# One 32-byte row of coefficients, joined factor loads and six ring slots in the opening of a fused FFN kernel

## What was changed

The eight coefficients are loaded as one contiguous row of 32 bytes, on ScalarE's DMA queue, instead of as a 128-row column of repeated single numbers on SyncE's queue. On chip VectorE repeats each number 16 times along the row, one matmul against a single 1.0 turns the row into a column in PSUM, and VectorE copies it to SBUF. The two low-rank factors of one half come as one transfer of 1024 columns from an array in which the host has put them side by side, with one semaphore in place of two. The first scaled factor's hi part is made by VectorE instead of ScalarE. The ring of raw slots grows from 4 to 6, at addresses that hold finished blocks of M only later; the pieces are assigned to slots anew, F01 comes ahead of W0, and the waits in front of the loads follow. TensorE first opens four of the first half's products with their hi*hi matmul and then closes them with the two others; it has 9 warm-up matmuls in place of 11, with the turning matmul behind the fifth. VectorE's order of sums and lo parts in the opening differs.

```diff
--- before.py
+++ after.py
@@ -31,13 +31,13 @@
 LANG_BIAS = 5.0
 SCALING = 2.0
 BELOW = -3.0e38
-RAW = 4
-WARM_UP = 11
+RAW = 6
+WARM_UP = (5, 4)
 KB = 1024
 
 
-PIECES = [("F00", 0), ("W0", 1), ("F01", 2), ("F02", 3), ("F03", 0), ("W1", 1), ("W2", 2),
-          ("F10", 3), ("F11", 0), ("F12", 1), ("F13", 2),
+PIECES = [("F00", 0), ("F01", 2), ("W0", 1), ("F02", 3), ("F03", 4), ("W1", 5), ("W2", 0),
+          ("F10", 1), ("F11", 2), ("F12", 3), ("F13", 4),
           ("W3", 0), ("W4", 1), ("W5", 0), ("W6", 1), ("W7", 0), ("W8", 1)]
 
 W_ROWS = [0, 4, 1, 5, 2, 6, 3, 8, 7]
@@ -95,7 +95,7 @@
 RIGHT = {"P1": B11, "P2": B21, "P3": B22, "P4": "T4", "P5": "T1", "P6": "T2", "P7": "T3"}
 
 
-def adaln_ffn(nc, xt, xn, ids, w_blocks, wr, a, lora_a, lora_b, ffn_w, bias, lora_weights, out):
+def adaln_ffn(nc, xt, xn, ids, w_blocks, wr, a, lora_ab, ffn_w, bias, lora_weights, out):
     f32, f32r, i32 = mybir.dt.float32, mybir.dt.float32r, mybir.dt.int32
     ALU = mybir.AluOpType
     ACT = mybir.ActivationFunctionType
@@ -118,6 +118,8 @@
         ident = sb("ident", [P, P])
         gh = sb("gh", [P, SUBS, ER])
         coef = sb("coef", [P, 1])
+        coef_raw = sb("coef_raw", [1, E])
+        coef_wide = sb("coef_wide", [1, ER])
         ids_raw = sb("ids_raw", [P, ROWS // P], i32)
         ids_rank = sb("ids_rank", [P, ROWS // P])
         rank = sb("rank", [P, ROWS // P, E])
@@ -166,7 +168,7 @@
                 "S1": 144, "S3": 148, "S4": 152}
         x_op = {k: at(f"x_{k}", kb, [P, 2, KH, P], f32r) for k, kb in X_AT.items()}
 
-        raw = [at(f"raw{s}", 184 + 4 * s, [P, 1024]) for s in range(RAW)]
+        raw = [at(f"raw{s}", 184 + 4 * s if s < 4 else 68 + 4 * s, [P, 1024]) for s in range(RAW)]
         x_raw = {k: at(f"raw_{k}", 184 + 2 * i, [P, HALF]) for i, k in enumerate(A_KINDS)}
         bf = at("bf", 192, [P, NH, 2, HALF], f32r)
 
@@ -178,6 +180,7 @@
         af_hi, af_lo = at("af_hi", 40, [P, D], f32r), at("af_lo", 44, [P, D], f32r)
         bf_hi, bf_lo = at("bf_hi", 48, [P, D], f32r), at("bf_lo", 52, [P, D], f32r)
         AF_STAGE, BF_STAGE = [0, 2], [1, 3]
+        COEF_BANK, WARM_BANK = 0, 7
         halves = [slice(h * HALF, (h + 1) * HALF) for h in range(NH)]
         s_raw = {k: at(f"raw_{k}", kb, [P, HALF]) for k, kb in (("S1", 176), ("S2", 178), ("S3", 124.5), ("S4", 116.5))}
 
@@ -190,15 +193,17 @@
         A_BANK, B_BANK, C_BANK = 0, 1, 2
 
         raw_loaded = [sem(f"raw_loaded{s}") for s in range(RAW)]
-        af_loaded = [sem(f"af_loaded{h}") for h in range(NH)]
-        bf_loaded = [sem(f"bf_loaded{h}") for h in range(NH)]
-        coef_loaded, aw_loaded = sem("coef_loaded"), sem("aw_loaded")
+        ab_loaded = [sem(f"ab_loaded{h}") for h in range(NH)]
+        coef_loaded, coef_spread, coef_turned, coef_ready = (sem(n) for n in ("coef_loaded", "coef_spread", "coef_turned",
+                                                                                 "coef_ready"))
+        aw_loaded = sem("aw_loaded")
         ids_loaded, bias_loaded = sem("ids_loaded"), sem("bias_loaded")
         x_loaded = {k: sem(f"x_loaded_{k}") for k in A_KINDS}
         nat_loaded = [sem(f"nat_loaded{b}") for b in range(2)]
         stored = [sem(f"stored{b}") for b in range(2)]
         af_hi_done, af_lo_done = sem("af_hi_done"), sem("af_lo_done")
-        bf_hi_done, bf_lo_done = sem("bf_hi_done"), sem("bf_lo_done")
+        bf_hi_done = [sem(f"bf_hi_done{h}") for h in range(NH)]
+        bf_lo_done = sem("bf_lo_done")
         ft_product, ft_added, ft_hi_done = sem("ft_product"), sem("ft_added"), sem("ft_hi_done")
         ft0_even_lo, ft0_odd_lo, ft1_lo = sem("ft0_even_lo"), sem("ft0_odd_lo"), sem("ft1_lo")
         w_hi_done, w_lo_done, w_front_lo = sem("w_hi_done"), sem("w_lo_done"), sem("w_front_lo")
@@ -237,17 +242,13 @@
             dram |= {f"F{h}{q}": ffn_w[h, q] for h in range(NH) for q in range(KD // 2)}
 
             def load_low_rank(h):
-                sp.dma_start(lora[:, AF_STAGE[h], :], lora_a[:, halves[h]]).then_inc(af_loaded[h], 16)
-                sp.dma_start(lora[:, BF_STAGE[h], :], lora_b[:, halves[h]]).then_inc(bf_loaded[h], 16)
-                if h == 0:
-                    sp.dma_start(coef[:, :], lora_weights.rearrange("(e a) -> e a", a=1)
-                                 .unsqueeze(1).to_broadcast([E, R, 1])).then_inc(coef_loaded, 16)
-
-
-            ended = {"F03": [(ft0_even_lo, 1), (ft0_odd_lo, 1)], "W1": [(w_lo_done, 1), (w_front_lo, 1)],
-                     "W2": [(ft0_even_lo, 2), (ft0_odd_lo, 2)], "F10": [(ft0_even_lo, 3), (ft0_odd_lo, 3)],
-                     "F11": [(ft0_even_lo, 4), (ft0_odd_lo, 4)], "F12": [(w_lo_done, 2), (w_front_lo, 2)],
-                     "F13": [(w_lo_done, 3)], "W3": [(ft1_lo, 4)], "W4": [(ft1_lo, 6)],
+                stage = lora[:, AF_STAGE[h]:BF_STAGE[h] + 1, :].rearrange("p n o -> p (n o)")
+                sp.dma_start(stage, lora_ab[h]).then_inc(ab_loaded[h], 16)
+
+
+            ended = {"W2": [(ft0_even_lo, 1), (ft0_odd_lo, 1)], "F10": [(w_lo_done, 1), (w_front_lo, 1)],
+                     "F11": [(ft0_even_lo, 2), (ft0_odd_lo, 2)], "F12": [(ft0_even_lo, 3), (ft0_odd_lo, 3)],
+                     "F13": [(ft0_even_lo, 4), (ft0_odd_lo, 4)], "W3": [(w_lo_done, 3)], "W4": [(ft1_lo, 2)],
                      "W5": [(w_lo_done, 4)], "W6": [(w_lo_done, 5)], "W7": [(w_lo_done, 6)], "W8": [(w_lo_done, 7)]}
             load_low_rank(0)
             for name, slot in PIECES:
@@ -323,14 +324,14 @@
         @block.scalar
         def _(act):
             def hi_af(h):
-                act.wait_ge(af_loaded[h], 16)
+                act.wait_ge(ab_loaded[h], 16)
                 nc.scalar.activation(af_hi[:, halves[h]], lora[:, AF_STAGE[h], :], ACT.Copy).then_inc(af_hi_done, 1)
 
             def hi_bf(h):
-                act.wait_ge(coef_loaded, 16)
-                act.wait_ge(bf_loaded[h], 16)
+                act.wait_ge(coef_ready, 1)
+                act.wait_ge(ab_loaded[h], 16)
                 nc.scalar.activation(bf_hi[:, halves[h]], lora[:, BF_STAGE[h], :], ACT.Copy, scale=coef[:, 0:1])\
-                  .then_inc(bf_hi_done, 1)
+                  .then_inc(bf_hi_done[h], 1)
 
             def hi_ft(h, *chunks):
                 for c in chunks:
@@ -409,8 +410,9 @@
                     act.wait_ge(c_done[12], q - 1)
                 nc.scalar.activation(c, bias_row[:, halves[1]], ACT.Copy).then_inc(c_set, 1)
 
+
+            act.dma_start(coef_raw[:, :], lora_weights.rearrange("(a e) -> a e", a=1)).then_inc(coef_loaded, 16)
             hi_af(0)
-            hi_bf(0)
             hi_af(1)
             hi_ft(0, 0, 1)
             hi_bf(1)
@@ -540,8 +542,23 @@
                 nc.vector.tensor_tensor(af_lo[:, halves[h]], lora[:, AF_STAGE[h], :],
                                         af_hi[:, halves[h]].bitcast(f32), sub).then_inc(af_lo_done, 1)
 
+            def spread_coef():
+
+                dve.wait_ge(coef_loaded, 16)
+                nc.vector.tensor_scalar(coef_wide[:, :].rearrange("p (e r) -> p e r", r=R),
+                                        coef_raw[:, :].unsqueeze(2).to_broadcast([1, E, R]), 1.0, None, mult)\
+                  .then_inc(coef_spread, 1)
+                dve.wait_ge(coef_turned, 1)
+                nc.vector.tensor_scalar(coef[:, :], ps[:, COEF_BANK, 0:1], 1.0, None, mult).then_inc(coef_ready, 1)
+
+            def hi_bf0():
+                dve.wait_ge(coef_ready, 1)
+                dve.wait_ge(ab_loaded[0], 16)
+                nc.vector.tensor_scalar(bf_hi[:, halves[0]], lora[:, BF_STAGE[0], :], coef[:, 0:1], None, mult)\
+                  .then_inc(bf_hi_done[0], 1)
+
             def lo_bf(h):
-                dve.wait_ge(bf_hi_done, h + 1)
+                dve.wait_ge(bf_hi_done[h], 1)
                 nc.vector.scalar_tensor_tensor(out=bf_lo[:, halves[h]], in0=lora[:, BF_STAGE[h], :],
                                                scalar=coef[:, 0:1], in1=bf_hi[:, halves[h]].bitcast(f32),
                                                op0=mult, op1=sub).then_inc(bf_lo_done, 1)
@@ -647,19 +664,20 @@
                 nc.vector.tensor_tensor(dst, (x_raw | s_raw)[kind][:, :], hi.bitcast(f32), sub)\
                   .then_inc(x_lo_done[kind], 1)
 
+            spread_coef()
+            hi_bf0()
             lo_af(0)
             lo_bf(0)
             add_ft(0, 0, 1)
             lo_af(1)
+            add_ft(0, 2, 3)
+            lo_bf(1)
+            lo_w_front(0)
             lo_ft0(1)
-            lo_bf(1)
-            add_ft(0, 2, 3)
-            lo_w_front(0)
-            add_ft(0, 4)
+            add_ft(0, 4, 5)
             lo_ft0(3)
-            add_ft(0, 5, 6)
+            add_ft(0, 6, 7)
             lo_ft0(5)
-            add_ft(0, 7)
             lo_ft0(7)
             lo_w_front(1)
             read_block(0)
@@ -871,21 +889,30 @@
 
         @block.tensor
         def _(pe):
+            def ft_open(h, c):
+
+                n = KD * h + c
```

(53 more changed lines are left out.)

## The program it belongs to

```python
# x: 2048 tokens x 1024; first layer (cond), eight experts of rank 16, two of them gated per token
base   = x @ W.T
logits = x @ Wr.T + 5 * one_hot(language_id)
gates  = softmax over the top two logits, zero elsewhere
cond   = base + 2 * sum_e gates[e] * (x @ A[e].T) @ B[e].T
# second layer (ffn), with a low-rank term of all eight experts
coef     = 2 * lora_weights                      # one number per expert
lora_out = sum_n (cond @ lora_A[n].T) @ (lora_B[n] * coef[n]).T
out      = x + cond @ ffn_W.T + bias + lora_out
```

## Where the time went without the edit

| what | before |
|---|---|
| median of 3 runs | 328.38 us (328.27 to 328.46) |
| the profiled execution's own time | 328.95 us |
| its span in the trace | 327.1 us |
| TensorE matmul busy | 320.6 us (98%) |
| TensorE weight loads | 268.8 us (82%) |
| VectorE | 184.1 us (56%) |
| ScalarE | 92.8 us (28%) |
| GpSimd | 37.0 us (11%) |
| granted TensorE clock | 1.00 of full speed |

### Its profile

How to read it: one execution, slowest core, us unless ns; L and a number is a source line. 1 busy time by engine, 2 the same in 40 slices (tenths; PEclk the granted TensorE clock), 3 DMA queues, 4 the chain that set the end, 5 groups by cost and what they waited for, 6 DMA issues and landing times.

```text
span 327.1 us, 4146 instructions
## 1 busy us (share of the span) xinstructions
PE 320.6 (98%) x1542; PEld 268.8 (82%) x1542; DVE 184.1 (56%) x415; ACT 92.8 (28%) x161; POOL 37.0 (11%) x27
## 2 busy tenths in 40 slices
PE   6999999999999999999999999999999999999996
PEld 5778888888888889988888898898898888888884
DVE  1956157264440398868917826835844863871621
ACT  3666143333240533323203301311221320320000
POOL 0678432022202000000000000000000000000000
PEclk9999999999999999999999999999999999999999
DMA  6784211012012534265064054144234315310012
GB/s 190 280 242 145 108 66 64 0 64 67 0 64 66 132 128 163 95 198 190 0 213 172 3 180 157 51 134 142 112 99 159 128 48 195 145 64 34 32 43 85
DMA packets 17083, 36.48 MB, mean 112 GB/s; under 512 B 2984, under 2 KB 4008, under 8 KB 17064
## 3 DMA queue, kind: packets, MB, share of 16 engines
q1 hardware_dynamic: 17064, 36.22, 33.2%
HBM read 27.83 MB, written 8.39 MB: 111 GB/s over the span
## 4 chain that ended last, share of the span: by engine, by line
PE 93%; DMA 2%; DVE 2%; ACT 1%; issue 1%; SPq 1%; POOL 0%; DVEq 0%
PE ps L965 47%; PE ps L914 10%; PE ps L912 10%; PE ps L909 9%; PE ps L954 9%; PE ps L976 2%; PE ps L975 2%; PE ps L974 2%; DMA lora<-in_lora_a 2%; ACT f_hi L338 1%; DVE raw L555 1%; DVE f_lo L560 1%; PE ps L985 1%; POOL f_lo L508 0%; PE ps L887 0%
## 5 line engine op out<-in xcount | busy, mean ns | idle before, releaser
L788 DVE TENSOR_TENSOR x_nat<-ps,x_nat 128x512 f32<-128x512 f32 x56 | 38.5, 691 | 72.3 <-PE ps L976 62.0
L965 PE MATMUL ps<-diff,x_S 128*128 128x512 f32 x288 | 68.6, 393 | 0.0
L965 PEld LDWEIGHTS ps<-diff,x_S 128*128 128x128 f32 x288 | 53.5, 188 | 10.9
L912 PE MATMUL ps<-f_lo,w_hi 128*128 128x512 f32 x144 | 56.3, 391 | 0.3 <-POOL f_lo L508 0.3
L909 PE MATMUL ps<-f_hi,w_lo 128*128 128x512 f32 x144 | 56.1, 390 | 0.1
L965 PE MATMUL ps<-direct,x_A 128*128 128x512 f32 x192 | 44.8, 389 | 0.0
L965 PEld LDWEIGHTS ps<-direct,x_A 128*128 128x128 f32 x192 | 36.0, 188 | 7.5
L914 PE MATMUL ps<-f_hi,w_hi 128*128 128x512 f32 x144 | 35.6, 389 | 0.0
L391 ACT ACTIVATE x_S<-raw_S 128x512 fp32r<-128x512 f32 x32 | 19.1, 628 | 56.9 <-PE ps L965 46.4
L912 PEld LDWEIGHTS ps<-f_lo,w_hi 128*128 128x128 f32 x144 | 27.0, 188 | 6.6 <-POOL f_lo L508 0.7
L909 PEld LDWEIGHTS ps<-f_hi,w_lo 128*128 128x128 f32 x144 | 27.0, 188 | 6.1 <-ACT f_hi L338 0.5
(11 more groups left out here) (93 smaller groups left out, 320.7 us busy)
## 6 DMA issues: line engine op xcount, KB each, us to landing
raw_A<-in_xt SPq DMA_DIRECT2D x32, 256.0 KB, 3.1
x_nat<-in_xn SPq DMA_DIRECT2D x16, 512.0 KB, 4.1
out_t<-x_nat SPq DMA_DIRECT2D x32, 256.0 KB, 2.1
raw<-in_w_blocks SPq DMA_DIRECT2D x9, 512.0 KB, 3.2
raw<-in_ffn_w SPq DMA_DIRECT2D x8, 512.0 KB, 5.3
lora<-in_lora_a SPq DMA_DIRECT2D x2, 256.0 KB, 4.4
lora<-in_lora_b SPq DMA_DIRECT2D x2, 256.0 KB, 4.5
bias_row<-in_bias SPq DMA_DIRECT2D x1, 512.0 KB, 4.0
```

What stands on the lines that cost most here:

```text
L788: nc.vector.tensor_tensor(quarter, ps[:, 3 * (q % 2) + bank, :], quarter, add).then_inc(done, 1)
L912: nc.tensor.matmul(dst, hi[:, c, :], f_lo[h][:, c, :], start=False, stop=False)
L965: ins = nc.tensor.matmul(dst, x[:, i, c, :], right(RIGHT[name], c, j), start=(first and n == 0), stop=(n == 3 * KH - 1), skip_group_check= ...
```

## Measured

New time over old: 1.0028, so close to no change.

The change made the kernel slower: 329.48 us median against 328.47 us before (8 runs each), a ratio of 1.0028 with a 95% interval of 1.0017 to 1.0039. The forecast was 2.6 us faster. The profiled execution after took 329.5 us, its median, with a span of 327.7 us; the profiled one of before took 328.95 us, 0.5 above its median, which is why the 0.6 us between the two spans is less than the 1.0 us between the medians.

A forecast was written before the change was run, and what follows sets the result against it. TensorE sets the end, so opening gains reach it: first product 1.8 us earlier plus 0.8 us of later waits gone make 2.6 us off 328.4, hence 325.8 us, range 324.9 to 327.4.

The forecast's parts named there:

- both factors would be on chip at about 4.4 us: Opening loads: 512 KB at the early slices' 250 GB/s, coefficients slightly sooner, both roundings done by 5.1 us.
- a gain of the opening reaches the end: Whole kernel: TensorE later issues without a gap and loads wait for finished work, so time saved early shortens the total.
- the first product would start at 5.2 us: Opening: the first low-rank product starts at about 5.2 us instead of 7.02, 1.8 us earlier.
- TensorE's pace was taken as 0.225 us throughout: TensorE: 0.225 us per matmul, from 178 matmuls in 40 us; 51 steps in the opening are 11.5 us.
- 0.8 us of 1.8 us of later waits would go: Between first product and first block's last split product (7.02 to 20.30 us before): 0.8 us of TensorE's waits vanish.
- the prediction's own measure: Opening: from the first low-rank product's start, 7.02 us before, to that of the first block's last split product, 20.30.
- VectorE's 4.89 busy microseconds of 5: Opening: VectorE is nearly full, and scaling moved onto it adds 0.7 us.
- the second half's factors are no longer late: Opening: second factors, 8.79 us before, arrive in time, helping remove VectorE's added 0.7 us and TensorE's later waits.
- the piece of ffn_w that no longer waits for a slot: Opening: the fourth weight piece needs no slot wait, helping remove VectorE's added 0.7 us and TensorE's later waits.
- The rival that was named: Opening: small row queues behind bulk loads, spread adds a round trip, first product about 8 us; 329.4 us, slower 0.07.

## Looking back

### Why the prediction was wrong

The measured outcome, 329.48 against 328.47 us, has one main cause: VectorE's new order of sums and subtractions puts three of its subtractions behind running GpSimd subtractions, which cost it waits of 1.1 us each against 0.9 and 0.5 before, and so the way from the first sum to the second block of the folded matrix M, where TensorE stops waiting for parts, grew from 14.24 to 14.83 us. (Counted from start to start of VectorE's instructions, the waits for GpSimd grew by 1.9 us; 1.2 us in which VectorE had stood idle until ScalarE's hi parts were there went in return, so about 0.7 is left.) With VectorE's order alone put back the kernel took 328.96 us, and that way was 14.12 us. With GpSimd's subtractions replaced by fills that read nothing it took 327.05 us, and no VectorE subtraction waited for GpSimd; the fills are also shorter than the subtractions, so not all of these 2.4 us are waits. The new order costs this where GpSimd begins first: with VectorE's new order kept and TensorE's order of the first products put back, VectorE began one subtraction 0.04 us ahead of GpSimd, had two such waits, and the way was 14.18 us. All this made a loss because the gain ahead of the first sum, which should have paid for it, did not come: the first sum started at 8.43 us, after 8.42 before.

Point by point:

- That both factors would be on chip at about 4.4 us, the coefficients sooner, and both rounded by 5.1, was right: 4.18, 1.93 and 5.26 us.
- That a gain of the opening reaches the end was right: in nine kernels the span ended 304.4 to 304.5 us after the second block's start.
- That the first product would start at 5.2 us and the opening so gain 1.8 us was the first step that failed. It started at 6.20, only 0.8 us sooner than before, held by the four warm-ups behind the turning matmul (2.08 us): with these left out it started at 5.30. And the 0.8 us were lost again before the first sum, since four products are opened before one is closed: from the first product to the first sum are 2.23 us, and before the change 1.40. With TensorE's order alone put back the first sum started at 7.36 us, 1.07 us sooner. The prediction took the start of the first product for the event that matters; it is the first finished product that VectorE waits for.
- TensorE's pace was taken as 0.225 us throughout. In the opening it is not: with the late warm-ups left out the first product started at 5.30 us, but at 0.43 us a matmul until 9.7, and the kernel took 329.68 us. In the changed kernel the warm-ups are broken at 3.95 us by the turning matmul, and its four opened products took 1.66 us, against 1.18 with the turn moved ahead of the warm-ups, where the kernel took 328.95 us.
- That 0.8 us of 1.8 us of later waits would go was the second step that failed, and has the wrong sign. In the prediction's own measure, from the first product's start to that of the last split product of the first block, the time grew by 1.5 us, from 13.28 to 14.75: 0.8 of it ahead of the first sum, as said, and 0.6 behind it. The prediction took VectorE's 4.89 busy microseconds of 5 for work, but 0.9 us of that stretch was already a wait for GpSimd, and the new order has 2.2 us of such waits between 12.1 and 15.6 us. "Busy" hid them.
- One reason given for these 0.8 us was that the second half's factors are no longer late. They came at 6.98 instead of 8.79 us, but were not used sooner: the first one's hi part was ready at 7.61, and VectorE, idle until 8.43, made the lo part only behind two sums, at 9.64 us against 9.71 before; TensorE stood 0.47 us for it. What an earlier place in VectorE's order would give was not tried.
- The other reason, the piece of ffn_w that no longer waits for a slot, had nothing to give: before the change no engine stood idle in the opening until the load of such a piece.
- The rival that was named, the small row stuck behind the bulk loads, did not happen: 1.93 us. Its time, 329.4 us, came out for another reason, by luck.

What is left of the change is worth something: with both orders put back and the turn ahead of the warm-ups the kernel took 327.97 us, 0.9980 of before (0.9971 to 0.9990).

What stays open is the split of the measured 1.0 us. The traces, one for each kernel, show 0.6 us; putting VectorE's order back took 0.5 us off the median. The two kernels with TensorE's order put back and with the turn moved ahead spread over 2 us from run to run. Both the moment at which TensorE's steps become fast and the 0.04 to 0.07 us by which VectorE or GpSimd begins its part of the weight piece first may be behind it. No run separates the two.

### What to carry to other kernels

Follow an earlier operand to the first result that another engine waits for, not to the first instruction that uses it; opening several accumulations at once moves the first finished one back. Before reordering an engine, compare the durations of equal instructions in its timeline: one that takes 1.78 us beside a 0.68 us twin is waiting inside its own bar, and the instruction that GpSimd runs beside it says for what. Warm-ups of TensorE are part of the opening's timing; a small matmul that had to go in among them did better ahead of eight than in the middle of nine, by 0.5 us of the medians, though with a spread of 2 us.

### What the runs showed of the hardware

A VectorE subtraction with both inputs in SBUF that starts during a GpSimd subtraction finishes 0.54 to 0.56 us after GpSimd's end, whatever its start: 0.68 us alone, 1.18 to 1.78 us when caught, and against GpSimd fills of zero 0.68 to 0.69 us. Sums with one input in PSUM are not stretched: two took 1.28 us during a GpSimd subtraction. When VectorE is first by as little as 0.04 us, GpSimd's takes 1.80 us instead of 1.31. The Trainium skill, "SBUF — State Buffer", section "Who interferes with whom", says that a VectorE instruction with two SBUF inputs contends with a GpSimd instruction that reads SBUF, not with one that only writes it, and that issue order decides who blocks; these runs agree on both points.

TensorE's matmuls of 512 columns stepped at 0.43 us until 9.7 and 11.4 us in the two kernels without warm-ups behind the turning matmul, which left it idle from 4.5 to 5.3 us, and at 0.23 us behind that, with a granted clock of 1.00 throughout. The kernel before was idle for 1.35 us ahead of its first product, behind eleven unbroken warm-ups, and stepped at 0.23 us from 8.14 us on. A low pace in an opening is thus seen in the steps between matmuls, and not in that column.

A column of 128 repeated numbers, 0.5 KB, was on chip 4.6 us after its issue (1.65 to 6.24 us), while the other loads fell to 82 and 115 GB/s; the row of 32 bytes took 1.2 us (0.73 to 1.93 us), and in that kernel the loads kept to 401 to 438 GB/s from 3 to 12 us. The two differ in more than form: the column was issued behind both factors on one queue, the row ahead of them on another, and the factors were joined in the same change, so the column's own share is not shown.
